# Logits of two row halves of TensorE, in two groups of four pieces, and a block copy between two guess operations

## The diff under test

The projection now writes K and Q of an even tile to the partitions 0 to 63 and 64 to 127, and of an odd tile the other way round (`wqk` holds w3, w12 and w3 again, so that two windows of 128 columns serve both orders). `q_st` holds a tile's Q in both halves, by two DMAs. A logits piece contracts over 64 partitions: even pieces take the even tiles with the lower half, odd pieces the odd tiles with the upper half, four tiles of 128 columns each, and one tile in the last two pieces (eight pieces instead of seven). They come in two groups of four, each over four banks, and each group waits once for the four banks. On ScalarE the copies of four, two and two pieces are placed around the copies of `bank_s` and of the last chunk, and `first_guess` or `move_guess` and `count_below` become two parts, between which a block copy is issued. `FILL` and the banks of the transposed chunks are changed, and beta is loaded in two pieces, with gamma before it in `wqk`.

```diff
--- before.py
+++ after.py
@@ -24,7 +24,8 @@
 LC = 512
-NL = -(-N // LC)
+NL = 8
+QK = 3 * DA
 AC = -(-NT // 4)
@@ -36,7 +37,7 @@
 EXACT_ROUNDS = 4
-FILL = ((3, 3, 4, 4, 4, 4, 3), (3, 3, 3, 3, 3, 3, 3, 3))
+FILL = ((1, 3, 4, 4, 4, 4, 2), (3, 3, 3, 3, 3, 3, 3, 2))
 SLACK = 4e-6
@@ -93,7 +94,7 @@
         ones = sb("ones", [P, 1])
-        wqk = sb("wqk", [P, 2 * P])
+        wqk = sb("wqk", [P, 2 * QK])
         w1t_sb = e_buf[1][0:DA, 0:D]
...
@@ -195,7 +196,8 @@
         h_banks = ((bank_s, bank_xa, bank_m), bank_l)
-        chunk_bank = [*bank_t, *bank_l, *bank_t, *bank_l[:2], bank_t[1]]
+        l_banks = (*bank_l, bank_t[0])
+        chunk_bank = [bank_t[1], *l_banks, bank_t[1], *bank_l, bank_t[1]]
 
@@ -254,6 +256,19 @@
 
+        def half_tiles(rows, c):
+
+            first = c // 2 * 4
+            wide = P - (NP - N) if c == NL - 1 else P
+            return rows[:, :].rearrange("p (t two n) -> p t two n", two=2, n=P)[
+                :, first:min(first + 4, HALF), c % 2, 0:wide]
+
+        def tiles_of(bank, c):
+
+            n = min(4, HALF - c // 2 * 4)
+            wide = P - (NP - N) if c == NL - 1 else P
+            return bank[:, 0:n * wide].rearrange("p (t n) -> p t n", n=wide)
+
         def chunk_of(step, k):
@@ -286,15 +301,18 @@
             sp.dma_start(x0, x).then_inc(x_in, 16)
-            sp.dma_start(beta[:, :], rows[:, D:2 * D]).then_inc(ln_in, 16)
+            sp.dma_start(beta[1], rows[:, D + P:2 * D]).then_inc(ln_in, 16)
             sp.dma_start(w1t_sb, w1t).then_inc(w_in, 16)
             sp.dma_start(w2_sb, w2).then_inc(w_in, 16)
             for c in range(2):
-                sp.dma_start(wqk[:, c * P:c * P + DA], w3[c * P:(c + 1) * P, :]).then_inc(wqk_in, 16)
+                for k_cols in (c * QK, c * QK + 2 * DA):
+                    sp.dma_start(wqk[:, k_cols:k_cols + DA], w3[c * P:(c + 1) * P, :]).then_inc(wqk_in, 16)
 
             def load_q(step, k, par):
 
-                sp.dma_start(q_st[par][0:DA, :], kq[step][DA:P, bass.ds(k * P, P)]).then_inc(q_in[par], 16)
+                q_rows = kq[step][0:DA, bass.ds(k * P, P)] if par else kq[step][DA:P, bass.ds(k * P, P)]
+                for half in range(2):
+                    sp.dma_start(q_st[par][half * DA:(half + 1) * DA, :], q_rows).then_inc(q_in[par], 16)
 
...
@@ -454,12 +473,13 @@
 
-            def project_kq(g, par, m):
+            def project_kq(g, par, m, odd):
 
                 pe.wait_ge(tr_ready, g + 3)
                 pe.wait_ge(kq_ready, 1 + m)
                 for c in range(2):
-                    last = mm(bank_m[:, 0:P], wqk[:, c * P:(c + 1) * P], tr[par][:, c * P:(c + 1) * P],
+                    cols = c * QK + odd * DA
+                    last = mm(bank_m[:, 0:P], wqk[:, cols:cols + P], tr[par][:, c * P:(c + 1) * P],
                               start=(c == 0), stop=(c == 1))
@@ -469,20 +489,19 @@
                 if ends:
-                    project_kq(k - 1, 1 - par, k - 1)
+                    project_kq(k - 1, 1 - par, k - 1, 1 - par)
 
             steps(pe, first_kq)
 
 
             def logits(step, k, par, chunks):
                 n = step * NT + k
-                pe.wait_ge(q_in[par], 16 * (step * PAIRS + k // 2 + 1))
+                pe.wait_ge(q_in[par], 32 * (step * PAIRS + k // 2 + 1))
                 for c in chunks:
-                    width = min(LC, N - c * LC)
-
-                    pe.wait_ge(l_copied, NL * n + c - 2 if c >= 3 else NL * n)
-
-                    mm(bank_l[c % 3][:, 0:width], q_st[par][:, :], kq[step][:, c * LC:c * LC + width],
+                    part = slice(c % 2 * DA, (c % 2 + 1) * DA)
+                    if c % 4 == 0:
+                        pe.wait_ge(l_copied, NL * n + c)
+                    mm(tiles_of(l_banks[c % 4], c), q_st[par][part, :], half_tiles(kq[step], c)[part],
                        start=True, stop=True).then_inc(l_done, 1)
@@ -526,9 +545,8 @@
                 transpose_a(0)
-                transpose_a(1)
                 pe.wait_ge(l_copied, logits_out)
-                for c in range(2, 5):
+                for c in range(1, 5):
                     transpose_a(c)
@@ -568,13 +586,13 @@
                         if real(k + 2):
-                            logits(step, k + 2, par, range(3))
+                            logits(step, k + 2, par, range(4))
 
                     if real(k + 1):
-                        logits(step, k + 1, 1 - par, range(3, NL))
+                        logits(step, k + 1, 1 - par, range(4, NL))
                     if real(k - 2):
                         if step == 0:
-                            project_kq(chunk_of(0, k - 2) + 7, 1, NT + k - 2)
+                            project_kq(chunk_of(0, k - 2) + 7, 1, NT + k - 2, par)
                         else:
@@ -586,7 +604,7 @@
                 logits(step, 0, 0, range(NL))
-                logits(step, 1, 1, range(3))
+                logits(step, 1, 1, range(4))
                 if step == 1:
...
@@ -683,11 +701,10 @@
                 for c in chunks:
-                    width = min(LC, N - c * LC)
                     act.wait_ge(l_done, NL * n + c + 1)
                     if c == 0:
                         act.wait_ge(a_ready, n)
-                    copy(e_buf[par][:, c * LC:c * LC + width], bank_l[c % 3][:, 0:width]).then_inc(l_copied, 1)
+                    copy(half_tiles(e_buf[par], c), tiles_of(l_banks[c % 4], c)).then_inc(l_copied, 1)
 
@@ -763,13 +780,8 @@
                 for i in range(moves):
-                    def begin(i=i):
-                        if i:
-                            move_guess(step, i - 1, par)
-                        else:
-                            first_guess(step, par)
-                        count_below(step, i, par)
-                    yield begin
+                    yield lambda i=i: move_guess(step, i - 1, par) if i else first_guess(step, par)
+                    yield lambda i=i: count_below(step, i, par)
                     yield lambda: mass_below(par)
@@ -829,13 +841,15 @@
                     if real(k + 1):
-                        copy_logits(step, k + 1, 1 - par, range(3))
-                    if real(k - 1):
-                        out_of_s(step, k - 1)
+                        copy_logits(step, k + 1, 1 - par, range(4))
                     if real(k - 2):
                         copy_last_chunk(step, k - 2)
                     if real(k + 1):
-                        copy_logits(step, k + 1, 1 - par, range(3, NL))
+                        copy_logits(step, k + 1, 1 - par, range(4, 6))
+                    if real(k - 1):
+                        out_of_s(step, k - 1)
+                    if real(k + 1):
+                        copy_logits(step, k + 1, 1 - par, range(6, NL))
                     for part in itertools.islice(product, 2):
```

More of the change, by code:

```diff
@@ L178, in build @@
         gamma = wqk[:, 0:D]
-        beta = sb("beta", [P, D])
+        beta = (wqk[:, D:D + P], sb("beta", [P, P])[:, :])
         norm_consts = sb("norm_consts", [P, 3])
@@ L321, in _ @@
                     sp.dma_start(gamma, rows[:, 0:D]).then_inc(ln_in, 16)
+                    sp.dma_start(beta[0], rows[:, D:D + P]).then_inc(ln_in, 16)
                 def loads(k, par):
@@ L378, in _ @@
             nc.gpsimd.memset(eps, LN_EPS)
-            for q in q_st:
-                nc.gpsimd.memset(q[:, :], 0.0)
             for e in e_buf:
@@ L406, in layer_out @@
                 pool.drain()
-                nc.gpsimd.tensor_tensor(row, row, beta[:, :], ALU.add)
+                for c in range(2):
+                    part = xs[:, bass.ds(t * W + c * P, P)]
+                    nc.gpsimd.tensor_tensor(part, part, beta[c], ALU.add)
                 pool.drain()
                 nc.gpsimd.tensor_tensor(row, row, x_st, ALU.add).then_inc(x1_ready, 1)
-            pool.wait_ge(ln_in, 32)
+            pool.wait_ge(ln_in, 48)
             for k in range(2):
@@ L434, in _ @@
             pe.wait_ge(w12_ready, 1)
-            pe.wait_ge(wqk_in, 32)
+            pe.wait_ge(wqk_in, 64)
             def transpose_blocks(bank, blocks):
@@ L665, in _ @@
             for c in range(2):
-                last = copy(wqk[:, c * P + DA:(c + 1) * P], bank_m[:, c * DA:(c + 1) * DA])
+                last = copy(wqk[:, c * QK + DA:c * QK + 2 * DA], bank_m[:, c * DA:(c + 1) * DA])
             last.then_inc(w12_ready, 1)
```

## What the kernel has to compute

```python
def adj_from_feats(Xa):                        # twice, s = 0, 1
    logits = (Xa @ W1) @ W2 @ (Xa @ W3).T      # 64 attention features
    # per row: keep the largest entries whose softmax reaches 0.9 in sum
    return softmax(where(keep, logits, -inf), axis=1)
Rf = S / S.sum(axis=1, keepdims=True); Rb = S / S.sum(axis=0)[:, None]
for s in range(2):
    A = adj_from_feats(Xa)
    Xf, Xb, Xa = Rf @ Xf, Rb @ Xb, A @ Xa
    Z = Z + (Xf @ U1[s] + Xb @ U2[s] + Xa @ U3[s])
x = x + layernorm(h + Z) * gamma + beta        # h = relu(layernorm(x)), the layer's X
# then a graph attention layer with gates on the new x (not touched by the change)
```

## Where the time went without the edit

| | value |
|---|---|
| three runs | 3001.32, 3007.76, 3010.78 us, median 3007.76 |
| profiled execution, its own time | 2999.51 us |
| its span in the trace | 2997.4 us |
| granted TensorE clock, mean | 0.982 of full speed |
| TensorE matmul (PE) busy | 2800.9 us (93%) |
| TensorE weight load (PEld) busy | 2065.3 us (69%) |
| VectorE (DVE) busy | 2189.8 us (73%) |
| ScalarE (ACT) busy | 1749.1 us (58%) |
| GpSimd (POOL) busy | 97.6 us (3%) |

### One profiled run, no edit

The page is one execution under the profiler, slowest core; times in us unless marked ns, Lnnn a source line. Parts: engine busy times, 40 slices in busy tenths (PEclk is TensorE's granted clock), DMA queues, the critical chain, the costliest instruction groups (busy, mean ns, idle before and its releaser), DMA issues.

```text
span 2997.4 us, 40921 instructions
## 1 busy us (share of the span) xinstructions
PE 2800.9 (93%) x11808; PEld 2065.3 (69%) x11808; DVE 2189.8 (73%) x5114; ACT 1749.1 (58%) x3128; POOL 97.6 (3%) x146
## 2 busy tenths in 40 slices
PE   4699999999999589999999999999998999999998
PEld 3477777777777346666666666666665888888887
DVE  4567677776677498888888888888885277677673
ACT  3777777777775577777767686777762421111110
POOL 0000000000000000000000101010001000000000
PEclk9899999999999799999999999999999999999999
DMA  1111111111111111111111111111111012222210
GB/s 50 48 47 47 59 58 47 47 47 58 59 46 47 48 35 38 37 39 39 38 51 37 39 37 39 37 39 37 39 50 59 5 72 97 75 75 87 83 73 30
DMA packets 35872, 149.40 MB, mean 50 GB/s; under 512 B 4785, under 2 KB 15088, under 8 KB 35440
## 3 DMA queue, kind: packets, MB, share of 16 engines
q1 hardware_dynamic: 35696, 147.76, 14.2%
HBM read 142.63 MB, written 3.41 MB: 49 GB/s over the span
## 4 chain that ended last, share of the span: by engine, by line
PE 71%; DVE 10%; issue 6%; ACTq 4%; ACT 4%; DVEq 4%; DMA 1%; POOLq 0%; POOL 0%; SPq 0%
PE bank_s L497 21%; PE bank_xa L451 12%; PE bank_l L631 10%; PE bank_t L626 9%; PE bank_l L485 7%; PE bank_m L451 4%; PE bank_t L440 3%; PE bank_l L440 2%; DVE tops L1245 2%; DVE a_buf L1001 2%; DVE cand L1010 2%; ACTq L735 1%; ACTq L710 1%; ACTq L700 1%; DVE col_part L1220 1%
## 5 line engine op out<-in xcount | busy, mean ns | idle before, releaser
L497 PE MATMUL bank_s<-fb,ring 128*128 128x512 f32 x1352 | 616.8, 592 | 0.0
L497 PEld LDWEIGHTS bank_s<-fb,ring 128*128 128x128 f32 x1352 | 254.2, 189 | 236.6 <-issue 227.1
L485 PE MATMUL bank_l<-kq,q_st 128*128 128x512 f32 (+1 forms) x728 | 321.0, 583 | 74.3 <-ACT e L644 69.9
L451 PE MATMUL bank_xa<-xs,tr 128*128 128x256 f32 x1352 | 326.4, 383 | 48.4 <-ACT tr L644 48.4
L644 ACT ACTIVATE e<-bank_l 128x512 f32<-128x512 f32 (+1 forms) x364 | 197.5, 567 | 227.8 <-PE bank_l L485 221.1
L497 PE MATMUL bank_s<-xs,ring 128*128 128x257 f32 x1352 | 327.0, 380 | 0.0
L451 PE MATMUL bank_xa<-xa,tr 128*128 128x256 f32 x1352 | 321.0, 379 | 0.0
L451 PEld LDWEIGHTS bank_xa<-xs,tr 128*128 128x128 f32 x1352 | 246.6, 189 | 99.9 <-ACT tr L644 67.5
L451 PEld LDWEIGHTS bank_xa<-xa,tr 128*128 128x128 f32 x1352 | 251.9, 189 | 86.3 <-issue 56.4
L631 PE MATMUL bank_l<-xa,kq 128*128 128x257 f32 x1352 | 299.5, 381 | 2.1 <-DVE kq L1348 2.1
L626 PE MATMUL bank_t<-fb,e 128*128 128x258 f32 x1352 | 299.0, 380 | 1.3 <-ACT fb L644 1.3
(11 more groups left out here) (213 smaller groups left out, 3707.0 us busy)
## 6 DMA issues: line engine op xcount, KB each, us to landing
ring<-in_adj_t SPq DMA_DIRECT2D x104, 832.0 KB, 4.5
e<-in_adj_t SPq DMA_DIRECT2D x52, 832.0 KB, 5.8
fb<-in_x SPq DMA_DIRECT2D x1, 3328.0 KB, 11.0
kq<-in_x SPq DMA_DIRECT2D x26, 128.0 KB, 4.3
out<-stage SPq DMA_DIRECT2D x25, 128.0 KB, 1.7
q_st<-kq SPq DMA_DIRECT2D x52, 32.0 KB, 1.8
kq<-in_u_all SPq DMA_DIRECT2D x1, 1536.0 KB, 6.5
ring<-in_rows SPq DMA_DIRECT2D x1, 384.0 KB, 3.5
```

Source lines behind the costliest of these rows:

```text
L451: last = mm(o, tr[par][:, b * P:(b + 1) * P], other, start=start, stop=stop)
L485: mm(bank_l[c % 3][:, 0:width], q_st[par][:, :], kq[step][:, c * LC:c * LC + width], start=True, stop=True).then_inc(l_done, 1)
L497: last = mm(bank_s[:, 0:width], ring[:, half, b * P:(b + 1) * P], src[:, j * row:j * row + width], start=(j == 0), stop=(j == NT - 1))
```

## A guess before measuring

TensorE was taken to set the pace in both attention steps, bar one stop in step 0. Savings of 81 us in step 0 and 39 us in step 1 sum to 120: 3007.8 - 120 = 2888 us, range 2845 to 2955.

## On the chip

Run time went down by 3.2%.

The kernel after takes 2909.89 us (median of four runs, 2900.38 to 2913.78) against 3007.27 us before: a ratio of 0.9676, with a 95% interval of 0.9649 to 0.9703. That is 97 us less. The forecast was 2888 us, 119 us less, in a range of 2845 to 2955.

A forecast was written before the change was run, and what follows sets the result against it.

The forecast's parts named there:

- TensorE's stop of 2.04 us in step 0: Step 0, fifth block copy: the split guess puts this copy ahead of the count, 3 us earlier, so the 2.04 us go.
- the halves overlap only by one record: Logits of a tile: record two of one piece runs beside record one of the next, 3.7 us, 1.9 less than 5.6.
- the two savings add in step 0: Step 0: 1.9 + 2.0 - 0.4 = 3.5 us a tile, of which ScalarE's loop should leave 3.1; 26 tiles, 81 us.
- VectorE has 2.5 us of room a tile in step 1: Step 1: VectorE's waits, 22.6 + 17.3 us over 16 tiles, fit nearly all of 1.9 us; 1.5 taken, 39 us.
- the groups of four make TensorE wait 0.4 us in step 0: Step 0, before the transposes: the group of four and the copies behind it may cost TensorE 0.4 us.
- the step 0 term: Step 0 share of the forecast saving: 3.1 us a tile over 26 tiles, 81 us.

## Looking back

### Why the prediction was nearly right, and where its steps missed

The main cause of the 97 us is one block copy. With nothing but the guess and the count made two parts, so that ScalarE copies a block for TensorE between them, the kernel took 2942.96 us instead of 3007 (64 us less). The rest of the change (logits on two halves in groups of four, with the new order of TensorE's products and the new banks) brings the other 33 us on top of it, and 35 us if it is made without the split (2971.94 us).

- **That TensorE's stop of 2.04 us in step 0 goes.** Right, and under-sized. The split alone brought the step 0 period from 33.93 to 31.45 us, 2.48 us, because the matmuls just ahead of the stop and behind it also took 0.5 us a tile more than elsewhere, and this went with it.
- **That the halves overlap only by one record, the second of a piece beside the first of the next (3.7 us for a tile's logits, from 5.6).** Wrong. Matmuls of the two halves start 7 ns apart and all of them are paired: the groups take 1.92 and 1.28 us, 3.2 us. With all pieces on one half they take 3.63 and 2.35 us and the kernel 3013.7 us, so the overlap is real and is needed. The Trainium skill, "TensorE: Matmul & The Clock Gate", Part 3, says that small matmuls in different row groups run concurrently and start about 4 ns apart; the trace agrees that they run concurrently, with starts 7 ns apart (13 ns in another order of the pieces). That the order within a group doesn't matter was unexpected too: with both lower pieces first, then both upper, the kernel took 2917.5 us.
- **That the two savings add in step 0 to 3.5 us a tile, less 0.4 us for a limit from ScalarE's loop (3.1 us a tile, 81 us).** This step missed in what the savings cost. Measured were 2.79 us a tile, 68 us over the periods of the trace. In the middle of step 0 the logits gave 2.38 us (1.9 forecast) and the stop 2.01 us; 1.00 us came back as two new waits of TensorE (0.8 forecast, 0.4 for the groups of four and 0.4 for ScalarE's loop), and 0.57 us as more time in its other matmuls, for which the sum had no term. These lengthen around each wait and at each change between matmuls of 128 and of 64 rows. Without the split the halves gave 0.07 us a tile; on top of the split 0.31 us. With the split alone TensorE had work 749 of 750 us at 31.45 us a tile; with both it had 726 of 750 us at 31.14. No engine works through then. In each tile TensorE waits 0.55 and 0.45 us for copies of ScalarE, ScalarE 0.67 and 1.69 us for logits and 2.83 us for the row maximum, VectorE 4.93 us for the copies. The round, as the waits draw it, goes from the last logits copies over the row maximum, the first exponential pass and the block copy behind it to TensorE, which then works without a wait through 20 of the 31.3 us until the next logits. It is read from one trace; no run changed the order of TensorE's products alone.
- **That VectorE has 2.5 us of room a tile in step 1, so that 1.5 us can be had (39 us).** The room was mis-sized. The sum took in 22.6 us of waits in "issue", which stand at the turn of a loop on every other tile; they stayed at 23.0 us after. Only the wait for logits copies was room, 17.3 us over 16 tiles, 1.1 us a tile. The period fell 0.92 us (24 us). A VectorE pass of 1.2 us more in each tile cost the kernel before 0.15 us a tile and the kernel after 1.11 us; 1.0 us less of VectorE work brought the kernel after from 47.27 to 46.45 us, where TensorE had work 847 of 850 us again. So before the change TensorE set the pace of step 1, with VectorE 1.1 us behind, and after it VectorE does.
- **That the groups of four make TensorE wait 0.4 us in step 0.** Of the right size: a wait of 0.55 us for logits copies stands ahead of the transposes.
- **What the sum left out: the opening and the end.** In the profiled execution after, the first tile began 13.2 us later (97.5 against 84.3 us). The projection's matmuls ran at about half speed there, as the last section shows; a kernel that differs from the one after only in step 1 had the first tile at 84.5 us, so this is not a fixed cost of the change. The end after the last tile was 7.7 us shorter, and why is not shown.

In sum, 120 us were forecast, and the two traces differ by 89 us: 68 us (81 forecast) in step 0, 24 us (39 forecast) in step 1, and 4 us lost outside them (13.2 us in the opening, against 1.6 and 7.7 us gained between the steps and at the end). The medians differ by 97 us, as the trace of the kernel before is of an execution 8 us quicker than its median; in which part of the kernel those 8 us lie is not known. That the step 0 term came as near as it did is in part luck: the logits gave 0.5 us a tile more than the forecast took, and the other matmuls, which it left out, took 0.6 us back.

### What to carry to other kernels

A wait that is a fraction of a stage's period may be worth more than the operation that looks expensive: look first at what a helper engine does between being able to deliver and delivering, and cut its long passes into parts there. Before adding two savings on one engine, ask which other round comes next and how far behind it is; once the stop was gone, the halves' 2.4 us bought 0.3 us in step 0. Count also what the neighbours lose: shorter logits made TensorE's other matmuls 1.1 us a tile longer in step 0. Count as an engine's room only waits for another engine's data: the waits in issue at a loop's turn did not shrink here when the data came sooner (22.6 and 23.0 us).

### What the runs showed of the hardware that was not expected

TensorE takes float32 matmuls of 64 rows on the two halves as two files: a matmul of 512 columns of the upper half started beside one of the lower half, ahead of one of 128 columns that stood before it in the program. The Trainium skill, "TensorE: Matmul & The Clock Gate", section "The mechanism", states that matmuls keep program order in start and end. As far as ScalarE's waits tell, that held for the counts of ended matmuls; it did not for the starts.

A logits group of 64 rows costs an extra 0.10 us where it starts (0.53 us from its first pair to the second, 0.43 us between the others), and the same where a matmul of all rows follows (0.52 us), whether it uses two halves or one. The matmul of all rows ahead of it is 0.09 us longer too (0.31 us to the next start, 0.22 us elsewhere).

The opening had two speeds. Timelines of TensorE in the projection, of the kernel before and then of the kernel after:

```profile
40.82 1.22 PE L462 MATMUL bank_m<-tr,wqk 128*128 128x128 f32 x4
...
42.60 0.70 PE L462 MATMUL bank_m<-tr,wqk 128*128 128x128 f32 x4
```

```profile
58.42 1.22 PE L482 MATMUL bank_m<-tr,wqk 128*128 128x128 f32 x4
```

In the kernel before four of these matmuls take 1.22 us at first and 0.68 to 0.71 us from 42.6 us on; in the kernel after they still take 1.22 us at 58 us, and the first logits pieces that follow are as slow (1.06 us for a record, 0.59 us in the later tiles). The windows table gives a granted clock of 1.00 for that stretch:

```profile
40.00:80.00 40.00, 37.96 (x142) 29.07 (x141) 16.54 (x46) 19.09 (x45) 0.00 (x0) 1.00 0.00 0
```

This 1.00 is not a reading. The clock's record in this trace has its first entry at 96.9 us, and the table prints 1.00 where there is no entry yet. In the trace before, the first entry stands at 42.6 us, and there the four matmuls go from 1.22 to 0.70 us. So the durations tell the level ahead of the first entry: the lower of the two, 1.2 GHz instead of 2.4, until 42.6 us before and until 96.9 us after.

Of six traces of kernels with the new logits, five have a late first tile (first exponential at 94 to 99 us) and one an early one (84.5 us); all three with the old logits have the early one. The first clock entry stands at 96.0 to 97.4 us in three of the five, at 77.5 and 63.8 us in the other two, and at 42 to 43 us in the four early ones. The run with one more VectorE pass differs from the kernel after only in step 1, behind the opening, and had the early one, so it isn't fixed by the code of the opening. What sets it was not tried.
